# A six-stage decoder on one core: the scan's fourth block weighed by two engines in turn, the relative values stored with the query innermost, and a ring of four weight buffers for the routed experts

## The chip, the core and the metric

The program runs on one core of a Trainium2 chip. It uses TensorE (PE, with its weight loads PEld), VectorE (DVE), ScalarE (ACT), GpSimd (POOL) and SyncE (SP, which issues DMAs). The metric is the device time of one execution in microseconds (us). Three executions of the kernel before took 1932.01, 1932.48 and 1936.26 us; the median is 1932.48 us.

## What is computed

The reference adds six residual layers to an input of 8 sequences of 256 tokens and 128 features, all in float32. The change touches the first three:

```
x = x + mamba(layernorm(x))        # 256 channels, 64 states per channel, a scan over 256 tokens
x = x + cross(layernorm(x), ctx)   # 16 heads of 64, relative keys and values, two more streams
x = x + experts(layernorm(x))      # one shared expert, the best 2 of 7 routed experts, 512 wide
x = x + channel_attention(...); x = x + autocorrelation(...); x = x + quantised_mlp(...)
```

The core of the first layer, for each state j of 64:

```
h = h * exp(delta * A[:, j]) + (delta * u) * B[j]    # per token, in order of time
y = y + h * C[j]
```

In the second layer the output gets `attn @ rel_v[dist]`, where `dist` is the clipped distance of a query and a key. Only the first 92 queries see distances that differ from the last one, so the kernel computes this term apart for 92 queries. In the third layer every token goes to two experts, and each expert is `down(silu(gate x) * (up x))`.

## The kernel before

The stages run one after the other, with a barrier between them.

**The scan (first stage).** The tokens are split in four quarters of 512 tokens, two channel halves side by side, so a tile is 128 channels x 1024. Each quarter runs 64 steps, one for each state j; n counts all 256 steps. A step passes through all engines:

- SP fetches row j of B, broadcast to 128 partitions. POOL multiplies it with `du` into `bx` (`weigh`, line 288), into one of two buffers.
- ACT makes the decay, two exponentials (`decays`, line 374), into one of two PSUM pairs.
- DVE scans (line 511) into one of two state buffers.
- PE turns the state's four blocks of 128 tokens (`turn_state`, line 616): blocks 2 and 3 first ("upper"), then 0 and 1 ("lower"), 8 transposes into two banks.
- The turned blocks are weighed by C: ACT weighs blocks 2, 0 and 1 into `hc` (`weigh_c`, lines 384 and 388). DVE weighs block 3 and adds it to a running total `y_last` in the same instruction (`add_last`, line 502).
- PE adds blocks 0 and 1 (line 625), and block 2 (line 626, 256 columns), into the bank pair y (`add_up`).

Each engine's queue is in order. On DVE it is scan n, then `add_last` of step n - 1. On ACT it is the decay of step n, then the weighing of step n - 2. On PE it is `turn_state` of step n, then `add_up` of step n - 1. The upper transposes of step n wait for scan n, for ACT's block 2 of step n - 1 (`upper_weighed`) and for DVE's `add_last` of step n - 1 (`last_added`), since both read the bank that they write. At a quarter's end ACT copies the sums (`copy_y`, line 396, 768 columns), PE turns them back (`turn_y`), DVE gates and PE projects them. This is woven into the first steps of the next quarter; after the fourth quarter it stands alone.

**The relative values (end of the second stage).** For each of 92 queries, two matmuls (line 1275) leave 64 columns (8 batches x 8 head pairs) in PSUM. ACT and DVE in turn copy groups of eight queries to `near`, which is laid out as 92 queries x 64 (lines 984 and 1099). Then 16 matmuls of 368 columns (4 batches x 92 queries, line 1285) apply the output projection. Float32 matmuls stand in the profile as two instructions each. Their moving operand is read across the queries, in steps of 64 floats.

**The routed experts (third stage).** The 22 groups of 256 gathered rows ("slots") run in order. POOL fetches the 786 KB of weights of slot i with an indirect DMA into `w_routed`, a ring of three (`fetch_weights`, line 1411). PE turns the rows (line 1662), runs gate and up (`slot_gate_up`, line 1673), and down (`slot_down_y`, line 1683). Its order is: rows of slot i + 2, gate and up of slot i + 1, down of slot i. ACT and DVE make the hidden values between. POOL then scatters the result with two more indirect DMAs (line 1430). The fetch for slot i + 3 waits until down of slot i is done, since it writes the same buffer.

Of the kernel before, what the change touches and what calls it, by code (L numbers as in the profile page):

```python
# [13 lines left out]
ALU = mybir.AluOpType  # L14
ACT = mybir.ActivationFunctionType
AX_X = mybir.AxisListType.X

P = 128
# [108 lines left out]
def mamba_stage(nc, io, x_res):  # L127
# [18 lines left out]
    with ExitStack() as ctx:  # L146
# [27 lines left out]
        hc = sb("hc", [P, HC_DEEP, 3 * DI])  # L174
        y_last = sb("y_last", [P, 2, DI])
        y_t = sb("y_t", [P, 3 * DI])
# [22 lines left out]
        def c_col(quarter, i, j):  # L199

            return c_cols[:, quarter * BLOCKS + i, bass.ds(j, 1)]

# [92 lines left out]
        def _(act):  # L295
# [83 lines left out]
            def weigh_c(quarter, j, n, slot):  # L379
# [4 lines left out]
                nc.scalar.activation(hc[:, slot, 2 * DI:3 * DI], turned_block(2), ACT.Identity,  # L384
                                     scale=c_col(quarter, 2, j)).then_inc(upper_weighed, 1)
# [6 lines left out]
            def copy_y(quarter):  # L392
# [3 lines left out]
                nc.scalar.activation(y_t[:], banks[:, y_bank:y_bank + 2, :].rearrange("p a n -> p (a n)")[:, 0:3 * DI],  # L396
# [18 lines left out]
        def _(dve):  # L415
# [76 lines left out]
            def add_last(quarter, j, n):  # L492

                quarter, j = before(quarter, j)
# [3 lines left out]
                if isinstance(j, int) and j == 0:  # L498
                    ins = nc.vector.tensor_scalar(total, turned_block(3), c_col(quarter, 3, j), None, ALU.mult)
                else:  # L500
                    dve.wait_ge(last_added, n)
                    ins = nc.vector.scalar_tensor_tensor(out=total, in0=turned_block(3), scalar=c_col(quarter, 3, j),  # L502
                                                         in1=total, op0=ALU.mult, op1=ALU.add)
                ins.then_inc(last_added, 1)
# [26 lines left out]
            def dve_step_of(quarter, j, n, slot):  # L531
# [7 lines left out]
                if not (isinstance(n, int) and n == 0):  # L539
                    add_last(quarter, j - 1, n - 1)  # L540
# [4 lines left out]
            add_last(QUARTERS - 1, NS - 1, QUARTERS * NS - 1)  # L545
# [4 lines left out]
        def _(pe):  # L550
# [56 lines left out]
            def turn_state(n, slot):  # L607

                pe.wait_ge(scanned, n + 1)
                for blocks, free, done in (((2, 3), (upper_weighed, last_added), upper_turned),  # L610
                                           ((0, 1), (lower_weighed,), lower_turned)):
                    for sem_free in free:
                        after(pe, sem_free, n)
# [7 lines left out]
            def add_up(n, slot, start=False, stop=False):  # L621
# [4 lines left out]
                nc.tensor.matmul(banks[:, y_bank + 1, 0:DI], ident[:], hc[:, slot, 2 * DI:3 * DI], start=start, stop=stop)\  # L626
                    .then_inc(summed, 1)

            def turn_y(quarter):
# [6 lines left out]
                pe.wait_ge(last_added, (quarter + 1) * NS)  # L636
# [1840 lines left out]
```

## Time and profile before

| What | Value |
|---|---|
| median of three executions | 1932.48 us (1932.01 to 1936.26) |
| the profiled execution, its own time | 1931.8 us |
| span of its trace | 1929.9 us |
| busy over the whole span | PE 85%, DVE 70%, ACT 66%, PEld 62%, POOL 57% |
| scan stage, 86 to 768 us of the span | 256 steps |
| relative values, 1287 to 1334 us | 20.1 us of it in the 16 matmuls of line 1285 |
| slots of the routed experts, 1412 to 1548 us | 22 slots |

The busy shares are means over stages with quite different limits. The stage to which a row belongs is read from its start time, counted in us from the span's start. An "idle" figure in brackets is the engine's idle time just before the instruction, with the instruction that ended it.

### The profile page before, as it was taken

The page shows a single profiled execution, that of the slowest core. Times are in us where ns is not written, and L with a number is a line of the kernel's source. Part 1 is how long each engine was busy: PE and PEld are TensorE (multiplying, and loading weights), DVE is VectorE, ACT ScalarE, POOL GpSimd, SP SyncE. Part 2 cuts the span into 40 slices and gives each one's busy share as a digit, 9 for nine tenths or more (in the row PEclk, how much of TensorE's full clock was granted, in tenths as well). Part 3 has the DMA queues.
Part 4 walks back from the last instruction along what each step waited for, and adds up shares of the span by engine and source line. Part 5 has one row for each costly group of instructions (what it writes and reads, how often), then busy time and mean ns, then how long its engine had stood idle before and what let it go on. Part 6 is the DMA issues. An engine that isn't in the chain of part 4 may idle for free. (4 is left out here: it accounts for less than half of the span.)

```text
span 1929.9 us, 33918 instructions
## 1 busy us (share of the span) xinstructions
PE 1632.5 (85%) x8992; PEld 1198.2 (62%) x8992; DVE 1357.9 (70%) x2384; ACT 1274.0 (66%) x3960; POOL 1094.0 (57%) x1227
## 2 busy tenths in 40 slices
PE   5699989989999999689999999998879937997824
PEld 2465565556556555478888888885568825665612
DVE  6899989999999999446666666652423354665477
ACT  4689989998998998347777777752212236776223
POOL 1289979998998997125565555651534442332024
PEclk9599999999999999899999999998989968998956
DMA  1133323332333332310000000102145424342000
GB/s 42 49 94 102 103 85 102 103 101 89 103 102 92 100 102 72 121 35 8 6 4 9 8 7 6 39 2 83 56 142 175 149 74 80 68 84 65 0 19 22
DMA packets 73756, 130.46 MB, mean 68 GB/s; under 512 B 10163, under 2 KB 32827, under 8 KB 72107
## 3 DMA queue, kind: packets, MB, share of 16 engines
q1 hardware_dynamic: 68040, 106.81, 19.1%
q0 software_dynamic: 5600, 22.30, 3.4%
q8 instruction: 48, 0.79, 0.2%
q14 instruction: 68, 0.56, 0.1%
HBM read 117.69 MB, written 14.29 MB: 68 GB/s over the span
## 5 line engine op out<-in xcount | busy, mean ns | idle before, releaser
L288 POOL TENSOR_TENSOR m_work<-m_du,m_b_rows 128x1024 f32<-128x1024 f32 x256 | 605.4, 2365 | 140.6 <-DVE m_work L511 69.9
L511 DVE TENSOR_TENSOR_SCAN m_work<-m_banks,m_work 128x1024 f32<-128x1024 f32 x256 | 581.7, 2273 | 3.2 <-ACT m_banks L374 2.8
L374 ACT ACTIVATE m_banks<-m_delta,m_a_neg 128x510 f32<-128x510 f32 x512 | 332.7, 683 | 32.9 <-DVE m_work L511 1.8
L616 PE MATMUL m_banks<-m_ident,m_work 128*128 128x128 f32 x2048 | 276.2, 279 | 72.0 <-DVE m_y_last L502 51.0
L616 PEld LDWEIGHTS m_banks<-m_ident,m_work 128*128 128x128 f32 x2048 | 224.4, 143 | 161.1 <-DVE m_work L511 112.0
L963 ACT ACTIVATE c_e_b<-c_banks,c_nmax 128x77 f32<-128x77 f32 (+2 forms) x768 | 243.4, 342 | 74.0 <-DVE c_nmax L1066 73.0
L625 PE MATMUL m_banks<-m_hc,m_ident 128*128 128x512 f32 x512 | 263.2, 596 | 0.4
L875 POOL TENSOR_TENSOR c_e_b<-c_e_b,c_z_inv 128x154 f32<-128x154 f32 (+2 forms) x384 | 170.2, 475 | 162.1 <-DVE c_z_inv L1075 160.2
L388 ACT ACTIVATE m_hc<-m_banks,m_c_cols 128x256 f32<-128x256 f32 x512 | 213.2, 469 | 1.0 <-PE m_banks L616 0.8
L626 PEld LDWEIGHTS m_banks<-m_hc,m_ident 128*128 128x128 f32 x512 | 97.6, 191 | 122.9 <-issue 122.9
L963 ACT ACTIVATION_READ_ACCUMULATOR c_e_b<-c_banks,c_nmax 128x1 f32 x768 | 164.6, 214 | 0.0
L1066 DVE TENSOR_REDUCE c_nmax<-c_banks 128x2 f32<-128x154 f32 (+2 forms) x384 | 104.7, 329 | 72.1 <-PE c_banks L1234 66.4
L626 PE MATMUL m_banks<-m_hc,m_ident 128*128 128x256 f32 x512 | 152.7, 380 | 0.0
L1817 ACT ACTIVATE h_e_b<-h_banks,h_nmax 128x256 f32<-128x256 f32 x256 | 119.1, 470 | 49.6 <-DVE h_nmax L1855 45.4
L1896 PE MATMUL h_banks<-h_e_b,h_q_heads 128*128 128x256 f32 x512 | 140.1, 397 | 6.1 <-POOL h_q_heads L1798 1.2
L1855 DVE TENSOR_REDUCE h_nmax<-h_banks 128x2 f32<-128x512 f32 x128 | 88.3, 691 | 74.5 <-PE h_banks L1906 74.5
L1261 PE MATMUL c_banks<-c_at_b,c_v_b 128*128 128x256 f32 x512 | 133.2, 383 | 1.4 <-DVE c_at_b L1089 0.8
L384 ACT ACTIVATE m_hc<-m_banks,m_c_cols 128x256 f32<-128x256 f32 x256 | 118.8, 464 | 21.8 <-PE m_banks L616 21.3
L502 DVE SCALAR_TENSOR_TENSOR m_y_last<-m_banks,m_c_cols,m_y_last 128x256 f32<-128x256 f32 x252 | 114.2, 453 | 10.3 <-ACT m_hc L384 10.1
L1896 PEld LDWEIGHTS h_banks<-h_e_b,h_q_heads 128*128 128x128 f32 x512 | 88.2, 192 | 32.7 <-POOL h_q_heads L1798 24.1
L1798 POOL TENSOR_TENSOR h_q_heads<-h_q_t,h_z_inv 128x16 f32<-128x16 f32 x128 | 27.9, 219 | 128.9 <-DVE h_z_inv L1850 77.1
L1261 PEld LDWEIGHTS c_banks<-c_at_b,c_v_b 128*128 128x128 f32 x512 | 87.2, 190 | 12.1 <-DVE c_at_b L1089 5.3
(396 smaller groups left out, 2830.9 us busy)
## 6 DMA issues: line engine op xcount, KB each, us to landing
m_b_rows<-m_b_scratch SPq DMA_DIRECT2D x256, 256.0 KB, 3.1
h_v_stack<-h_piece_scratch SPq DMA_DIRECT2D x24, 192.0 KB
h_k_stack<-h_piece_scratch SPq DMA_DIRECT2D x72, 64.0 KB
c_weights<-in_c_weights SPq DMA_DIRECT2D x1, 3072.0 KB, 12.0
h_piece_scratch<-h_pieces SPq DMA_DIRECT2D x8, 384.0 KB, 2.8
e_x_sorted<-in_e_fill SPq DMA_DIRECT2D x1, 2838.0 KB
e_rows<-e_x_sorted SPq DMA_DIRECT2D x22, 129.0 KB, 2.2
e_y_back<-e_y_pairs SPq DMA_DIRECT2D x8, 256.0 KB, 5.1
```

What stands on the lines that cost most here:

```text
L288: nc.gpsimd.tensor_tensor(bx[slot % 2].rearrange("p (k n) -> p k n", k=CT), du[:, :, cols], over_k(b_rows[:, slot, :]), ALU.mult).then_inc ...
L374: ins = nc.scalar.activation(time(decay[slot % 2])[:, 2 * k:2 * k + 2, 1:], time(delta[:, k, cols])[:, :, 1:], ACT.Exp, scale=a_neg[:, k, ...
L388: ins = nc.scalar.activation(hc[:, slot, i * DI:(i + 1) * DI], turned_block(i), ACT.Identity, scale=c_col(quarter, i, j))
L511: nc.vector.tensor_tensor_scan(state[slot], decay[slot], bx[slot], 0.0, ALU.mult, ALU.add)\
L616: ins = nc.tensor.transpose(turned_block(i)[:, k * P:(k + 1) * P], state[slot % 2][:, k * QUARTER + i * P:k * QUARTER + (i + 1) * P], iden ...
L625: nc.tensor.matmul(banks[:, y_bank, :], ident[:], hc[:, slot, 0:2 * DI], start=start, stop=stop)
L626: nc.tensor.matmul(banks[:, y_bank + 1, 0:DI], ident[:], hc[:, slot, 2 * DI:3 * DI], start=start, stop=stop)\
L875: ins = nc.gpsimd.tensor_tensor(e_b[:, n % DEEP, :, k0:k1], e_b[:, n % DEEP, :, k0:k1], bcast(z_inv[:, n % DEEP, :, seg], k1 - k0), ALU.mult)
L963: ins = nc.scalar.activation(e_b[:, n % DEEP, a, k0:k1], s_bank[n % 2][:, a, k0:k1], ACT.Exp, bias=nmax[:, n % DEEP, a, seg:seg + 1], accu ...
L1261: ins = nc.tensor.matmul(o_bank[pair % 2][:, m % 2, :], v[:, kt, pair * P:(pair + 1) * P], at_b[:, m % 2, kt, :], start=(kt == 0), stop=(k ...
L1817: ins = nc.scalar.activation(e_b[:, n % DEEP, a, :], s_bank[n % DEEP][:, a, :], ACT.Exp, bias=nmax[:, n % DEEP, a:a + 1], accum_out=z_sum[ ...
L1896: ins = nc.tensor.matmul(y_bank[b % 2], q_heads[:, a, m, :], e_b[:, n % DEEP, a, :], start=(m == 0 and a == 0), stop=(m == H - 1 and a == 1))
```

## The change

**In the scan,** block 3 of the turned state is weighed by turns. In the even steps, except j = 0, DVE adds it to `y_last` as before. In the odd steps and at j = 0, ACT weighs it into `hc`, which becomes 4 x 256 wide, and PE adds blocks 2 and 3 together, 512 columns. DVE then runs `add_last` only after an odd scan; the upper transposes of an even step no longer wait for DVE. At a quarter's end, `copy_y` copies 1024 columns, and `turn_y` turns block 3 from both sums, 20 instructions for 16.

```
-                nc.scalar.activation(hc[:, slot, 2 * DI:3 * DI], turned_block(2), ACT.Identity,
-                                     scale=c_col(quarter, 2, j)).then_inc(upper_weighed, 1)
+                for i in (2,) if on_vector(j, slot) else (2, 3):
+                    ins = nc.scalar.activation(hc[:, slot, i * DI:(i + 1) * DI], turned_block(i), ACT.Identity,
+                                               scale=c_col(quarter, i, j))
+                ins.then_inc(upper_weighed, 1)
...
-                if not (isinstance(n, int) and n == 0):
+                if slot == 1 and not (isinstance(j, int) and j == 1):
                     add_last(quarter, j - 1, n - 1)
...
-                    for sem_free in free:
-                        after(pe, sem_free, n)
+                    after(pe, free, n)
+                    if done is upper_turned and slot % 2 == 1 and not first:
+                        pe.wait_ge(last_added, n)
...
-                nc.tensor.matmul(banks[:, y_bank + 1, 0:DI], ident[:], hc[:, slot, 2 * DI:3 * DI], start=start, stop=stop)\
-                    .then_inc(summed, 1)
+                width = 2 * DI if start or slot % 2 == 1 else DI
+                nc.tensor.matmul(banks[:, y_bank + 1, 0:width], ident[:], hc[:, slot, 2 * DI:2 * DI + width],
+                                 start=start, stop=stop).then_inc(summed, 1)
...
+                for k in range(CT):
+                    nc.tensor.matmul(banks[:, y_bank + k, 3 * P:4 * P], y_last[:, quarter % 2, k * P:(k + 1) * P],
+                                     ident[:], start=False, stop=False)
```

DVE in the settled loop of a quarter, with the semaphores that each row waits for. Before, two steps (the row of line 511 is the scan, that of 502 is `add_last`):

```order
L509 REGISTER_ALU [waits m_lower_turned]
L511 SCALAR_TENSOR_TENSOR m_work<-m_banks,m_work 128x1024 [waits m_bx_ready,m_decay_ready]
L502 ISA [waits m_last_added,m_upper_weighed,m_upper_turned]
L502 SCALAR_TENSOR_TENSOR m_y_last<-m_banks,m_c_cols,m_y_last 128x256
L509 REGISTER_ALU [waits m_lower_turned]
L511 SCALAR_TENSOR_TENSOR m_work<-m_banks,m_work 128x1024 [waits m_bx_ready,m_decay_ready]
L502 ISA [waits m_last_added,m_upper_weighed,m_upper_turned]
L502 SCALAR_TENSOR_TENSOR m_y_last<-m_banks,m_c_cols,m_y_last 128x256
```

The same place now (516 is the scan, 508 is `add_last`):

```order
L516 SCALAR_TENSOR_TENSOR m_work<-m_banks,m_work 128x1024 [waits m_bx_ready,m_decay_ready]
L514 REGISTER_ALU [waits m_lower_turned]
L516 SCALAR_TENSOR_TENSOR m_work<-m_banks,m_work 128x1024 [waits m_bx_ready,m_decay_ready]
L508 ISA [waits m_last_added,m_upper_weighed,m_upper_turned]
L508 SCALAR_TENSOR_TENSOR m_y_last<-m_banks,m_c_cols,m_y_last 128x256
```

One of the two `add_last` is gone from the pair of steps. ACT in the same loop, the odd step of a pair, before (374 is the decay, 384 weighs block 2, 388 weighs blocks 0 and 1):

```order
L374 ACTIVATE m_banks<-m_delta,m_a_neg 128x2x255
L374 ISA
L374 ACTIVATE m_banks<-m_delta,m_a_neg 128x2x255
L124 REGISTER_ALU
L384 ISA
L384 ACTIVATE m_hc<-m_banks,m_c_cols 128x256
L388 ISA
L388 ACTIVATE m_hc<-m_banks,m_c_cols 128x256
L388 ISA
L388 ACTIVATE m_hc<-m_banks,m_c_cols 128x256
```

and now (378, 389 and 394 are the same three):

```order
L378 ACTIVATE m_banks<-m_delta,m_a_neg 128x2x255
L378 ISA
L378 ACTIVATE m_banks<-m_delta,m_a_neg 128x2x255
L124 REGISTER_ALU
L389 ISA
L389 ACTIVATE m_hc<-m_banks,m_c_cols 128x256
L389 ISA
L389 ACTIVATE m_hc<-m_banks,m_c_cols 128x256
L394 ISA
L394 ACTIVATE m_hc<-m_banks,m_c_cols 128x256
L394 ISA
L394 ACTIVATE m_hc<-m_banks,m_c_cols 128x256
```

The odd step has a sixth activation. The even step has five as before.

**In the relative values,** the same memory is seen as 64 x 92, with the query innermost (`rv_rows`). The copies read PSUM in steps of 64 floats and write runs of eight, and the 16 matmuls read runs of 92 floats.

```
+        rv_rows = near_flat.rearrange("p (a i) -> p a i", i=NEAR)
...
-                nc.scalar.activation(near[:, i:i + k, :], pj[0].rearrange("p (i a) -> p i a", a=BP)[:, 0:k, :], ACT.Copy)\
+                nc.scalar.activation(rv_rows[:, :, i:i + k], pj[0].rearrange("p (i a) -> p a i", a=BP)[:, :, 0:k], ACT.Copy)\
...
-                                           near[:].rearrange("p i (b a) -> p b a i", a=PAIRS)[:, 4 * c:4 * c + 4, pair, :],
+                                           rv_rows.rearrange("p (b a) i -> p b a i", a=PAIRS)[:, 4 * c:4 * c + 4, pair, :],
```

**In the routed experts,** the ring of gathered weights has four places for three, while the ring of rows keeps three.

```
-                after(pool, slot_down, i - RING + 1)
+                after(pool, slot_down, i - W_RING + 1)
...
-            fetch_weights(1)
-            fetch_weights(2)
+            for i in range(1, W_RING):
+                fetch_weights(i)
             for i in range(GROUPS):
-                if i + RING < GROUPS:
-                    fetch_weights(i + RING)
+                if i > 0 and i - 1 + W_RING < GROUPS:
+                    fetch_weights(i - 1 + W_RING)
```

POOL at the start of the slots, before (the scatter of the rows, then fetches of weights and scatters of results):

```order
L1417 DMA e_x_sorted<-e_xn,e_place_i 5632x129 x16
L1411 DMA e_w_routed<-in_e_routed,e_w_row 128x1536 x3
L1430 DMA e_y_pairs<-e_y_rows,e_back 9728x128 x2
L1411 DMA e_w_routed<-in_e_routed,e_w_row 128x1536
L1430 DMA e_y_pairs<-e_y_rows,e_back 9728x128 x2
```

and now:

```order
L1426 DMA e_x_sorted<-e_xn,e_place_i 5632x129 x16
L1420 DMA e_w_routed<-in_e_routed,e_w_row 128x1536 x3
L1439 DMA e_y_pairs<-e_y_rows,e_back 9728x128 x2
L1420 DMA e_w_routed<-in_e_routed,e_w_row 128x1536
L1439 DMA e_y_pairs<-e_y_rows,e_back 9728x128 x2
```

The rows stand alike, but the three together were the fetches for slots 1, 2 and 3, the third of them behind the wait for down of slot 0. Now that third one has no such wait, and each later fetch, still of slot i + 3, waits for down of slot i - 1, which the scatter ahead of it has awaited already.

## Rows read from the trace of the kernel before

**Rows 1.** Window of the scan: length, busy us by engine, PE clock, DMA share, GB/s.

```profile
86.00:768.00 682.00, 619.87 (x3164) 403.59 (x3164) 665.58 (x517) 622.72 (x1279) 603.23 (x256) 0.99 0.31 97
```

**Rows 2.** Groups by line, settled steps: busy us, mean ns, idle before, releaser.

```profile
L511 DVE TENSOR_TENSOR_SCAN m_work<-m_banks,m_work 128x1024 f32<-128x1024 f32 x52 | 118.1, 2271 | 0.0
L374 ACT ACTIVATE m_banks<-m_delta,m_a_neg 128x510 f32<-128x510 f32 x102 | 66.3, 681 | 7.2
```

**Rows 3.** Timeline of one settled step: start us, length us, engine, line, operation.

```profile
502.23 1.30 ACT L374 ACTIVATE m_banks<-m_delta,m_a_neg 128x510 f32<-128x510 f32 x2
502.28 4.83 POOL L288 TENSOR_TENSOR m_work<-m_du,m_b_rows 128x1024 f32<-128x1024 f32 x2 [0.31 <-DVE m_work L511]
502.39 2.28 DVE L511 TENSOR_TENSOR_SCAN m_work<-m_banks,m_work 128x1024 f32<-128x1024 f32 x1
...
503.46 0.46 ACT L384 ACTIVATE m_hc<-m_banks,m_c_cols 128x256 f32<-128x256 f32 x1
503.52 1.02 PE L625 MATMUL m_banks<-m_hc,m_ident 128*128 128x512 f32 x2
503.83 0.83 ACT L388 ACTIVATE m_hc<-m_banks,m_c_cols 128x256 f32<-128x256 f32 x2
...
504.38 0.59 PE L626 MATMUL m_banks<-m_hc,m_ident 128*128 128x256 f32 x2
...
504.59 0.45 DVE L502 SCALAR_TENSOR_TENSOR m_y_last<-m_banks,m_c_cols,m_y_last 128x256 f32<-128x256 f32 x1
504.97 2.28 DVE L511 TENSOR_TENSOR_SCAN m_work<-m_banks,m_work 128x1024 f32<-128x1024 f32 x1
...
505.19 1.06 PE L616 MATMUL m_banks<-m_ident,m_work 128*128 128x128 f32 x8 [0.21 <-DVE m_y_last L502]
```

**Rows 4.** Timeline where ACT falls behind, first steps of the second quarter.

```profile
281.54 0.83 ACT L388 ACTIVATE m_hc<-m_banks,m_c_cols 128x256 f32<-128x256 f32 x2
...
282.25 1.30 ACT L374 ACTIVATE m_banks<-m_delta,m_a_neg 128x510 f32<-128x510 f32 x2
```

**Rows 5.** Timeline at the first change of quarters: the copy of the sums.

```profile
259.40 0.81 ACT L396 ACTIVATE m_y_t<-m_banks 128x768 f32<-128x768 f32 x1 [1.58 <-PE m_banks L626]
```

**Rows 6.** One tile's lines: count, ns min/median/max, starts, forms.

```profile
L1285 PE MATMUL c_banks<-c_near,c_w_o x32: 797/797/837, 1309.8 to 1329.0; 128*128 128x368 f32 x32
L984 ACT ACTIVATE c_near<-c_banks x6: 597/597/598, 1289.0 to 1308.3; 128x512 f32<-128x512 f32 x6
L1099 DVE COPY c_near<-c_banks x6: 425/691/692, 1291.0 to 1309.2; 128x512 f32<-128x512 f32 x5, 128x256 f32<-128x256 f32 x1
L1151 PE MATMUL c_banks<-c_xn_t,c_weights x32: 472/472/821, 803.0 to 821.4; 128*128 128x368 f32 x32
L948 ACT ACTIVATE c_rel<-c_banks x12: 380/593/594, 838.2 to 849.9; 77x512 f32<-77x512 f32 x11, 77x256 f32<-77x256 f32 x1
L1043 DVE COPY c_rel<-c_banks x12: 408/686/689, 838.2 to 849.9; 77x512 f32<-77x512 f32 x11, 77x256 f32<-77x256 f32 x1
```

**Rows 7.** Timeline of the slots, first rows to last gate and up.

```profile
1404.69 0.96 POOL L1411 DMA_INDIRECT e_w_routed<-in_e_routed,e_w_row  x1 [0.30 <-issue]
...
1412.10 0.69 PE L1662 MATMUL e_banks<-e_ident,e_rows 128*128 128x128 f32 x2 [2.25 <-DMA e_rows<-e_x_sorted]
...
1417.65 3.62 PE L1673 MATMUL e_banks<-e_rows_t,e_w_routed 128*128 128x256 f32 x16
...
1453.98 0.98 POOL L1411 DMA_INDIRECT e_w_routed<-in_e_routed,e_w_row  x1 [2.24 <-ACT e_y_rows L1456]
1454.55 3.69 PE L1673 MATMUL e_banks<-e_rows_t,e_w_routed 128*128 128x256 f32 x16 [1.17 <-DVE e_back L1558]
...
1460.09 3.62 PE L1673 MATMUL e_banks<-e_rows_t,e_w_routed 128*128 128x256 f32 x16
...
1538.18 3.69 PE L1673 MATMUL e_banks<-e_rows_t,e_w_routed 128*128 128x256 f32 x16
```

**Rows 8.** The weights' tile: issue to landing of the 22 fetches.

```profile
DMA to landing us min/median/max: 5.2/5.4/7.2
```

More of the change, by code:

```diff
@@ L201, in c_col, with on_vector @@
             return c_cols[:, quarter * BLOCKS + i, bass.ds(j, 1)]
+        def on_vector(j, slot):
+            return slot % 2 == 0 and not (isinstance(j, int) and j == 0)
         loaded = sem("loaded")
@@ L497, in add_last @@
                 dve.wait_ge(upper_weighed, n + 1)
-                if isinstance(j, int) and j == 0:
-                    ins = nc.vector.tensor_scalar(total, turned_block(3), c_col(quarter, 3, j), None, ALU.mult)
-                else:
[L501 to L504, printed above, removed]
+                if isinstance(j, int) and j == 2:
+                    nc.vector.tensor_scalar(total, turned_block(3), c_col(quarter, 3, j), None, ALU.mult)\
+                        .then_inc(last_added, 3 if quarter == 0 else 4)
+                else:
+                    dve.wait_ge(last_added, n - 1)
+                    nc.vector.scalar_tensor_tensor(out=total, in0=turned_block(3), scalar=c_col(quarter, 3, j),
+                                                   in1=total, op0=ALU.mult, op1=ALU.add).then_inc(last_added, 2)
             def scan(n, slot):
@@ L605, in _, with turn_state @@
             pe.wait_ge(c_copied, 1)
-            def turn_state(n, slot):
+            def turn_state(n, slot, first=False):
                 pe.wait_ge(scanned, n + 1)
-                for blocks, free, done in (((2, 3), (upper_weighed, last_added), upper_turned),
-                                           ((0, 1), (lower_weighed,), lower_turned)):
-                    for sem_free in free:
-                        after(pe, sem_free, n)
+                for blocks, free, done in (((2, 3), upper_weighed, upper_turned), ((0, 1), lower_weighed, lower_turned)):
+                    after(pe, free, n)
+                    if done is upper_turned and slot % 2 == 1 and not first:
+                        pe.wait_ge(last_added, n)
                     for i in blocks:
@@ L635, in turn_y @@
                     nc.tensor.matmul(banks[:, y_bank + k, :], skip_diag[:, k, :], u[:, k, cols], start=True, stop=False)
-                pe.wait_ge(last_added, (quarter + 1) * NS)
+                pe.wait_ge(last_added, (quarter + 1) * NS - 1)
+                for k in range(CT):
+                    nc.tensor.matmul(banks[:, y_bank + k, 3 * P:4 * P], y_last[:, quarter % 2, k * P:(k + 1) * P],
+                                     ident[:], start=False, stop=False)
                 for i in range(BLOCKS):
                     for k in range(CT):
-                        src = y_last[:, quarter % 2, k * P:(k + 1) * P] if i == 3 else \
-                            y_t[:, i * DI + k * P:i * DI + (k + 1) * P]
-                        ins = nc.tensor.matmul(banks[:, y_bank + k, i * P:(i + 1) * P], src, ident[:],
+                        ins = nc.tensor.matmul(banks[:, y_bank + k, i * P:(i + 1) * P],
+                                               y_t[:, i * DI + k * P:i * DI + (k + 1) * P], ident[:],
                                                start=False, stop=(i == BLOCKS - 1))
@@ L664, in _ @@
                     add_up(n0 - 1, (n0 - 1) % HC_DEEP, stop=True)
-                turn_state(n0 + 1, 1)
+                turn_state(n0 + 1, 1, first=True)
                 if quarter > 0:
@@ L1098, in _ @@
                 dve.wait_ge(rv_done, i // 8 + 1)
-                nc.vector.tensor_copy(near[:, i:i + k, :], pj[1].rearrange("p (i a) -> p i a", a=BP)[:, 0:k, :])\
+                nc.vector.tensor_copy(rv_rows[:, :, i:i + k], pj[1].rearrange("p (i a) -> p a i", a=BP)[:, :, 0:k])\
                     .then_inc(rv_copied[1], 1)
@@ L1367, in experts_stage @@
             "gu_done", "silu_done", "h_done", "down_done", "y_added"))
-        w_loaded, row_loaded = ([sem(f"{n}{i}") for i in range(RING)] for n in ("w_loaded", "row_loaded"))
+        w_loaded = [sem(f"w_loaded{i}") for i in range(W_RING)]
+        row_loaded = [sem(f"row_loaded{i}") for i in range(RING)]
         y_stored = [sem(f"y_stored{i}") for i in range(Y_RING)]
```

22 lines of the change are left out of this document (10 added, 12 removed).

## The prediction

> **What bounds the kernel now.** I read the page for the stages first, then three views: the timeline of one settled scan step, the lines of the `near` tile, and the timeline of the slots. The three parts of the change lie in three stages with barriers between, so their gains add. Start times below are read from the rows; a difference of two starts on one engine is what an instruction costs there when nothing waits, since ends overlap with the next start.
>
> *Scan.* The window holds 256 steps in 682 us [rows 1]. Of the 255 gaps between scan starts on the timeline, 223 are 2.57 or 2.58 us: two scans start at 502.39 and 504.97 [rows 3]. There DVE never idles [rows 2]: the scan holds it for 2.20 us (502.39 to 504.59), `add_last` for 0.38 (504.59 to 504.97). DVE is the bound. ACT is close behind. Its decay starts at 502.23, block 2 follows after 1.23, block 0 after another 0.37 [rows 3]; where ACT is late and waits for nothing, the pair of blocks 0 and 1 holds it for 0.71 (281.54 to 282.25) [rows 4]. That makes 2.31 us of work in 2.57; the rest is idle, 7.2 us in 51 steps as the profile counts it [rows 2].
>
> *Relative values.* The 32 matmul instructions with steps of 64 floats take 797 ns each; 32 of the same shape, 368 columns in four runs of 92, take 472 [rows 6]. The first ones run alone on PE, for 20 us.
>
> *Slots.* Gate and up start at 1417.65 in slot 1 and at 1538.18 in slot 21, so 20 slots take 120.5 us, 6.03 each. The slot from 1454.55 to 1460.09, in which PE issues without a pause, takes 5.54. Ahead of it PE idled 1.17 us [rows 7]. The releaser named there is DVE's `e_back`, but that belongs to a slot further on. What this slot needs besides is its weights, and their fetch needs 5.4 us to land, at times 7.2 [rows 8]. The fetch of a slot is issued after down of three slots before; 1453.98 is such a start, for slot 8 [rows 7]. With some 0.8 us (an estimate: the fetch hears of down through a semaphore and pays 0.30 of issue [rows 7]) from down's end to the issue, the weights come about 6.2 us after it, and PE would want them after 5.8 (two slots' work without one down and the rows). So the weights are a little late in most slots.
>
> **Scan, part by part.** Work of each engine in a pair of steps, now:
> - DVE: 2 x 2.20 + 0.38 = 4.78 us (5.15 before).
> - ACT: 2 x 2.31 + 0.37 for block 3 of the odd step = 4.99 us.
> - POOL: two products, one merged row of 4.83 us with their gap [rows 3], so about 4.93 with the gap after. It is also in a loop with the scan: a product may start when the scan two steps back has ended. Scan 2.28, product 2.37, and the two handoffs (0.13 to 0.2 each): 4.9 to 5.05 for two steps.
> - PE: the transposes 0.9 (an estimate from 1.06, less the drain of the last), blocks 0 and 1 0.86 (503.52 to 504.38), block 2 half of that, 0.43; in the odd step now 0.86 as it is 512 columns wide. Sum 2 x 1.76 + 0.43 + 0.86 = 4.81 us.
>
> ACT becomes the bound, at about 5.0 us a pair instead of 5.15, or 2.50 a step. Is its work fed in time? Block 2 of step n waits for PE's upper transposes, and those of step n + 1 for ACT's blocks 2 and 3 of step n. Between them ACT has blocks 0 and 1 and a decay to do, 0.71 + 1.23 = 1.94 us. PE hears of an end in 0.15 (504.59 + 0.45 to 505.19), and for half of the eight transposes, 1.06 long in all [rows 3], I estimate 0.65 with their drain. So about 1.1 us of cover is left; block 3 costs what ACT itself spends on it. If this cover were gone, the pair would grow by what is missing. The odd transposes still wait for `add_last` on DVE; behind that PE instruction stand the lower transposes and `add_up`, and ACT waits for them, but DVE is 0.2 us ahead per pair.
>
> Gain in settled steps: 223 x (2.573 - 2.50) = 16 us. Against that, each of the three changes of quarters and the end pay: 256 more columns in the copy, 0.81 / 3 = 0.27 [rows 5], block 3 of j = 0 on ACT 0.37, the last sum 0.43 wider, four more turning matmuls 4 x 0.11. That is 1.5 us four times, 6 us, for all of this stands in one line from copy to gate. I add 1.5 us because the pipeline has to settle again in alternating steps. **Scan: -8.5 us.** Bounds: 4.96 a pair with half these costs gives -14; a pair that keeps 0.1 us of handoff (5.09) gives 0.
>
> **Relative values.** 32 x (0.797 - 0.472) = 10.4 us by durations. By starts it is 20.06 us less half of that, about 9.9, since 368 columns at the rate of blocks 0 and 1 (512 columns in 0.43 [rows 3]) are 0.31. The copies change their pattern too: they read in steps of 64 floats and write runs of eight. `rel`, copied from PSUM earlier in this stage, has this same pattern, and takes 593 ns on ACT and 686 on DVE, against 597 and 691 of the present copies [rows 6]. Cost nothing. PE fills a group in 1.9 us, so a copy twice as long would still be hidden, except the last. **-9.9 us**, bounds -8 to -10.4.
>
> The Trainium skill, page "SBUF — State Buffer", section "SBUF: two separate sides", says that PSUM has 8-byte cachelines and that a non-contiguous pattern there slows matmuls. Applied to the copies, which now read PSUM so, this would speak against the change. Were each last copy doubled, the sum would lose some 0.5 us by that rule; the rows of `rel` show no such price for ACT and DVE.
>
> **Routed experts.** The fetch of slot i + 3 now stands behind the scatter of slot i - 1 and waits for no later event. After down of slot i - 1 come, as I estimate, 0.6 us of copy and 0.8 to POOL's start, then two scatters and the fetch at 1.28 each (0.98 with 0.30 between): it is issued some 4 us after down of i - 1 and lands near 9.4 (5.4) or 11.2 (7.2 [rows 8]). PE wants it 5.54 + 5.8 = 11.3 us after. So the wait goes in nearly all slots, and PE's own 5.54 is next. 20 x (6.03 - 5.54) = 9.8 us. At the start, the fetch for slot 3 now follows that for slot 2 (1404.69) at once, while PE still awaits the second block of rows until 1412.10 [rows 7]. I take 0.8 us for that, between 0 and 3. **-9.0 us**, bounds -5 (late landings remain half the time) to -10.5.
>
> The Trainium skill, "DMA: Bandwidth & Descriptors", section "Queues, rings and completion order", says that each DMA engine goes round-robin between the queues that have work. By this rule rows and weights share the engines at the start, and the early fetch can only delay the rows there. The sum would be 0.8 us better without it.
>
> **Sum.** 8.5 + 9.9 + 9.0 = 27.4 us off the profiled execution's 1931.8: 1904.4. The median lies 0.7 above that execution: 1905.1 us.
>
> **Rivals.**
> - *The scan gains nothing* (14%). ACT pays 0.13 us of waiting in each step as it does now [rows 2, 3], besides its 4.99: 5.25 a pair at worst, 5.1 to 5.2 if only some steps wait. For it: the POOL loop lies within 0.1 us of ACT's sum, so two engines can take turns in waiting. Against it: ACT then has its inputs early. The changes of quarters still cost 6: between 1912 and 1920, 1916 at a loss of 2.5 in the scan.
> - *The fetch stays late* (8%). Behind two scatters on the same queue, weights land 2 us later than now. Then half the slots still wait: 1909 to 1913.
> - *Slower than before* (2%). Place: the upper transposes of an even step, which wait for ACT's second instruction. If PE and ACT then hand over in one line (0.15 + 0.65 + 0.13 + 0.83 on ACT, with the decay of 1.23 pushed behind), every odd step loses its 1.1 us of cover and more. It decides from 5.26 a pair: 111 pairs x 0.115 + 6 eats the 18.9 us of the other two parts. At 5.4 the time is 1948.
> - *The change doesn't do what it says* (4%): the matmuls of 368 columns stay at 0.62 us because something other than the step slows them: 1915.
>
> **How the numbers follow.** The forecast has 72%, 1897 to 1912 by its own bounds. 1905.1 is its time. The range must take in most of the first rival and the ends of the unknown handoffs: 1896 to 1917. A measurement tells 0.2% (3.9 us) from no change: faster by more has 0.95, within it 0.03, slower 0.02.
>
> **What would show it.** Right: settled gaps between scans that alternate and average 2.50, ACT's idle before the decay gone, DVE idle before some scans; line 1285's successor at 0.31 us a start and some 10 us in all; no idle before gate and up, 5.5 us a slot. Wrong: gaps that average 2.57 or more with ACT idle, named as waiting for PE or DVE; gaps in the changes of quarters that grow by more than 2 us each; fetches that land after 7 us; a first slot that starts later than 1412.6 - 18.

## The result, and the profile after

The changed kernel takes 1902.66 us (median of 4 runs, 1900.22 to 1906.08), against 1932.24 for the kernel before: a ratio of 0.9844 (95% interval 0.9821 to 0.9866). It is 29.6 us faster; 27.4 were forecast, and 1905.1 us with the range 1896 to 1917. The profiled execution took 1900.22 us, its span is 1898.4, 31.5 less than before. Piece by piece in the two traces, from start to start; a stage ends with its last instruction:

| Piece | before | after | measured | forecast |
|---|---|---|---|---|
| scan, first to last scan start | 679.08 | 667.69 | -11.4 | |
| last scan to the stage's end | 15.29 | 16.65 | +1.36 | -8.5 with the row above |
| 16 matmuls of the relative values | 20.06 | 10.13 | -9.9 | -9.9 |
| rest of the cross-attention | 531.00 | 529.12 | -1.9 | 0 |
| experts up to gate and up of slot 1 | 83.50 | 82.85 | -0.65 | +0.8 |
| 20 slots | 120.53 | 108.95 | -11.6 | -9.8 |
| last slot to the stage's end | 25.48 | 25.09 | -0.4 | 0 |
| the three stages behind | 365.3 | 369.0 | +3.7 | 0 |
| ahead of the scan | 86.50 | 85.75 | -0.75 | 0 |

All three terms are there, two of them larger than forecast. The stages behind the change lost 3.7 us in this pair of profiles.

*The scan.* The window answering [rows 1]: length, busy us by engine with instructions, granted clock, DMA share, GB/s. Then a settled stretch of 102 us.

```profile
85.50:757.00 671.50, 659.17 (x3183) 406.21 (x3184) 635.84 (x386) 642.73 (x1411) 597.79 (x255) 0.99 0.32 99
477.00:579.00 102.00, 102.00 (x494) 61.77 (x493) 101.12 (x62) 102.00 (x227) 95.90 (x42) 1.00 0.36 105
```

In the second line ACT (the fourth busy figure) is full and DVE (the third) no longer quite. PE (the first) stands as full too, but the ends of its instructions are modelled by the profile. The groups by line in the same 102 us, answering [rows 2]; columns are busy us, mean ns of one, idle before and releaser:

```profile
L516 DVE TENSOR_TENSOR_SCAN m_work<-m_banks,m_work 128x1024 f32<-128x1024 f32 x42 | 95.0, 2285 | 0.9
L378 ACT ACTIVATE m_banks<-m_delta,m_a_neg 128x510 f32<-128x510 f32 x83 | 59.8, 823 | 0.0
```

ACT's idle before the decay, 7.2 us in [rows 2], is gone. DVE's idle of 0.9 us in 42 steps has no releaser named, so these rows alone don't say which engine is the bound; the runs below that change ACT's work do. One pair of steps on the timeline (start, length), answering [rows 3]:

```profile
504.06 1.44 ACT L378 ACTIVATE m_banks<-m_delta,m_a_neg 128x510 f32<-128x510 f32 x2
...
505.30 0.59 ACT L389 ACTIVATE m_hc<-m_banks,m_c_cols 128x256 f32<-128x256 f32 x1
...
505.65 0.96 ACT L394 ACTIVATE m_hc<-m_banks,m_c_cols 128x256 f32<-128x256 f32 x2
...
506.37 1.44 ACT L378 ACTIVATE m_banks<-m_delta,m_a_neg 128x510 f32<-128x510 f32 x2
506.62 4.58 DVE L516 TENSOR_TENSOR_SCAN m_work<-m_banks,m_work 128x1024 f32<-128x1024 f32 x2
...
507.59 0.97 ACT L389 ACTIVATE m_hc<-m_banks,m_c_cols 128x256 f32<-128x256 f32 x2
...
508.30 0.99 ACT L394 ACTIVATE m_hc<-m_banks,m_c_cols 128x256 f32<-128x256 f32 x2
...
509.04 1.44 ACT L378 ACTIVATE m_banks<-m_delta,m_a_neg 128x510 f32<-128x510 f32 x2
```

From start to start ACT pays 1.24, 0.35, 0.72, 1.22, 0.71, 0.74: 4.98 for the pair, with no pause between. The line of 389 with x2 is blocks 2 and 3 of an odd step. The gaps between scan starts alternate, 2.21, 2.78, 2.29 and 2.69 around this pair, which is 4.983 a pair on average over the quarters' settled parts (5.146 before).

*The relative values.* The 16 matmuls on PE's timeline, before and after:

```profile
1309.77 20.06 PE L1285 MATMUL c_banks<-c_near,c_w_o 128*128 128x368 f32 x32 [0.58 <-issue]
```

```profile
1297.08 10.13 PE L1293 MATMUL c_banks<-c_near,c_w_o 128*128 128x368 f32 x32 [0.58 <-issue]
```

The tile's lines answering [rows 6]: ns min/median/max, first and last start.

```profile
L1293 PE MATMUL c_banks<-c_near,c_w_o x32: 472/472/548, 1297.1 to 1306.7; 128*128 128x368 f32 x32
...
L992 ACT ACTIVATE c_near<-c_banks x6: 597/597/597, 1276.3 to 1295.6; 128x512 f32<-128x512 f32 x6
L1107 DVE COPY c_near<-c_banks x6: 425/692/693, 1278.3 to 1296.6; 128x512 f32<-128x512 f32 x5, 128x256 f32<-128x256 f32 x1
```

The matmuls fell from 797 to 472 ns, and the copies with the new pattern cost what the old ones did (597 and 691 in [rows 6]).

*The slots.* The timeline answering [rows 7]; 1420 is the weights' fetch, 1671 the turning of the rows, 1682 gate and up.

```profile
1386.75 1.09 PE L1671 MATMUL e_banks<-e_ident,e_rows 128*128 128x128 f32 x4 [7.71 <-DMA e_rows<-e_x_sorted]
...
1388.01 6.33 PE L1682 MATMUL e_banks<-e_rows_t,e_w_routed 128*128 128x256 f32 x16 [0.17 <-DVE e_back L1567]
...
1399.85 3.62 PE L1682 MATMUL e_banks<-e_rows_t,e_w_routed 128*128 128x256 f32 x16
...
1403.59 0.98 POOL L1420 DMA_INDIRECT e_w_routed<-in_e_routed,e_w_row  x1 [0.30 <-issue]
...
1405.31 3.62 PE L1682 MATMUL e_banks<-e_rows_t,e_w_routed 128*128 128x256 f32 x16
```

From 1399.85 to 1405.31 a slot takes 5.46, and no gate and up after the first has an idle time ahead of it. The 20 slots from slot 1 to slot 21 as windows, before and after (length, then PE's busy time):

```profile
1417.65:1538.18 120.53, 112.18 (x680) 101.03 (x679) 38.09 (x81) 31.76 (x60) 55.36 (x57) 1.00 0.50 164
```

```profile
1394.39:1503.34 108.95, 108.95 (x681) 100.69 (x679) 38.17 (x81) 31.74 (x60) 54.45 (x56) 1.00 0.52 174
```

Before, PE idled 8.35 us in them, now not at all; a slot takes 5.45 on average. The fetch follows the scatters at once ("issue", 0.30).

### The profile page after: what moved, and what is told of

Same layout as the page of the kernel before. It is cut to its first block and busy times, and to the rows that moved or that the text cites. A ratio compares the mean times of both kernels' runs of the same rounds, so it can differ in the third digit from the quotient of the medians.

```text
span 1898.4 us, 33773 instructions
## 1 busy us (share of the span) xinstructions
PE 1661.9 (88%) x9006; PEld 1202.3 (63%) x9008; DVE 1327.6 (70%) x2252; ACT 1293.7 (68%) x4092; POOL 1088.0 (57%) x1227
## 5 line engine op out<-in xcount | busy, mean ns | idle before, releaser
L378 ACT ACTIVATE m_banks<-m_delta,m_a_neg 128x510 f32<-128x510 f32 x512 | 361.9, 801 | 1.2 <-DVE m_work L516 1.2
L394 ACT ACTIVATE m_hc<-m_banks,m_c_cols 128x256 f32<-128x256 f32 x512 | 242.5, 587 | 0.0
L389 ACT ACTIVATE m_hc<-m_banks,m_c_cols 128x256 f32<-128x256 f32 x388 | 194.5, 575 | 23.7 <-PE m_banks L620 23.7
L631 PE MATMUL m_banks<-m_hc,m_ident 128*128 128x512 f32 (+1 forms) x512 | 208.7, 489 | 0.0
L1097 DVE COPY c_at_b<-c_banks 128x512 f32<-128x512 f32 x128 | 86.4, 675 | 0.0
```

The costliest lines, as they stand in the source:

```text
L378: ins = nc.scalar.activation(time(decay[slot % 2])[:, 2 * k:2 * k + 2, 1:], time(delta[:, k, cols])[:, :, 1:], ACT.Exp, scale=a_neg[:, k, ...
L389: ins = nc.scalar.activation(hc[:, slot, i * DI:(i + 1) * DI], turned_block(i), ACT.Identity, scale=c_col(quarter, i, j))
L394: ins = nc.scalar.activation(hc[:, slot, i * DI:(i + 1) * DI], turned_block(i), ACT.Identity, scale=c_col(quarter, i, j))
L631: nc.tensor.matmul(banks[:, y_bank + 1, 0:width], ident[:], hc[:, slot, 2 * DI:2 * DI + width], start=start, stop=stop).then_inc(summed, 1)
```

## The experiments

**The three parts, each alone on the kernel before** (each is its own hunks of the diff shown above).

> Kernel before with the scan's part alone. Theory: the three parts lie in stages with barriers between and add; the trace of the changed kernel gives the scan -10.0 us from its first to its end (last scan start minus first 679.1 to 667.7, then 1.35 later to the stage's end). So about 1922 us, a ratio of 0.9948, with settled pairs of 4.985 us. Rival: some of the scan's gain is lost again in the stages behind it, because their clock or their transfers fall otherwise (the changed kernel's two stages behind the experts took 4 us longer than before although nothing in them was touched): then the stages behind show it here too, and the time is 1924 to 1927.

Measured: 1923.15 us, ratio 0.9950 (0.9935 to 0.9966); the kernel before took 1934.20 beside the three. The scan starts span 669.7 us, 2.0 more than in the changed kernel, as two of its three changes of quarters hold the dip of the clock told in the last section. The settled pair is 4.983; the three stages behind take 366.9. The ratio is the theory's; the rival is taken up below.

> Kernel before with the relative values' part alone. Theory: the 32 matmuls take 10.1 us instead of 20.1 and nothing else moves: 1932.2 - 9.9 = 1922.3 us, ratio 0.9949. Rival: the stage gained 11.8 in the changed kernel, 1.9 of it ahead of these matmuls; if that belongs to this part, 1920.4 and the stretch ahead of them is shorter here too; if it doesn't, that stretch is as before.

Measured: 1924.61 us, ratio 0.9953 (0.9939 to 0.9968). The stretch ahead of the matmuls is as before to 0.4 us, so the 1.9 us in the table are not shown to be of this part. In this profile the matmuls take 11.82 us, not 10.13; first the timeline of PE, then the window around them (PE busy first, granted clock third from the end):

```profile
1308.97 11.82 PE L1286 MATMUL c_banks<-c_near,c_w_o 128*128 128x368 f32 x32 [0.58 <-issue]
```

```profile
1308.00:1320.00 12.00, 11.42 (x38) 6.83 (x35) 0.42 (x1) 0.56 (x2) 0.00 (x0) 0.86 0.00 0
```

The granted clock is 0.86 there and 1.00 in the same place of the changed kernel. So this part is worth 9.9 us, or 8.2 where the lower clock falls into it.

> Kernel before with the fourth place for weights alone. Theory: 20 slots at 5.46 instead of 6.03 give -11.5, the start of slot 0 changes by less than 1, so 1920 to 1921.5 us, ratio 0.994. Rival: the 2 us that the experts gained ahead of slot 0 in the changed kernel are of this part too (the early fetch of slot 3's weights): then slot 0 starts 76.5 us after the stage's start instead of 78.4, and the time is 1918 to 1919. If instead the early fetch delays the rows, slot 0 starts later than 78.4.

Measured: 1921.52 us, ratio 0.9938 (0.9922 to 0.9954). PE's gate and up in slots 1, 2 and 21:

```profile
1417.34 3.62 PE L1674 MATMUL e_banks<-e_rows_t,e_w_routed 128*128 128x256 f32 x16
1422.80 3.62 PE L1674 MATMUL e_banks<-e_rows_t,e_w_routed 128*128 128x256 f32 x16
...
1526.29 3.62 PE L1674 MATMUL e_banks<-e_rows_t,e_w_routed 128*128 128x256 f32 x16
```

1417.34 to 1526.29 is 108.95, as in the changed kernel. With three places the 20 slots took 120.5, 120.0 and 123.0 us in three profiles, with four or five 108.95 to 109.02 in eleven. Slot 0 starts 79.1 us after the stage's start (78.4, 79.0 and 78.9 with three places), so the 2 us that the changed kernel gained there are not shown to be of the fetch. From the stage's start to slot 1 the profiles with three places show 83.5, 84.1 and 84.5 us, the changed kernel 82.9 and, in its second profile, 84.5; this run shows 84.0. The early fetch neither helps nor delays by an amount that these runs can tell.

The three ratios add to 1 - 0.0159 = 0.9841. The changed kernel once more, beside the kernel before:

> The changed kernel itself once more, with more rounds. The three parts alone gave ratios of 0.9950, 0.9953 and 0.9938 to the kernel before. Theory (they add, nothing lost or won between stages): 1 - 0.0050 - 0.0047 - 0.0062 = 0.9841. Rival (the stages behind lose 4 us only where all three parts are in): 0.986.

Measured: 1901.67 us, ratio 0.9851 (0.9833 to 0.9868). The kernel before took 1932.23 beside it. The sum lies in the interval, and so does the rival's 0.986; the three stages behind, 368.0 us in this profile, decide it no better. They take 366.9, 367.2 and 368.3 with one part alone and between 368.0 and 372.1 in the other runs with all parts. The kernel before, 365.3 in its one profile, is the lowest of them all. Whether 1 or 2 of these us are of the change stays open.

**What bounds the changed scan.** The kernels from here to the later copy were executed once each, so they are compared by the stretch of the trace that they change, not by their whole time.

```
-                for i in (2,) if on_vector(j, slot) else (2, 3):
+                for i in (2, 3) if isinstance(j, int) and j == 0 else (2,):
...
-                width = 2 * DI if start or slot % 2 == 1 else DI
+                width = 2 * DI if start else DI
```

> Changed kernel, in which block 3 of the odd steps (but j = 0) is neither weighed nor added up, on no engine: that part of the sum is left out. ACT then has 4.62 us of work a pair, DVE 4.78, PE 4.38. Theory (ACT bounds the changed scan, next to it is GpSimd's loop of scan, product and two handoffs, 4.9 to 5.05 worked out from the trace of before): a pair goes from 4.985 to about 4.90, and the scan ends 9 us earlier. Rival 1 (GpSimd's loop already bounds): a pair stays at 4.98. Rival 2 (the loop is no bound): DVE's 4.78 shows, 23 us earlier.

Measured: 4.915 us a pair, the scan 655.8 us from first to last start. DVE and POOL on the timeline of two steps:

```profile
498.88 2.29 DVE L516 TENSOR_TENSOR_SCAN m_work<-m_banks,m_work 128x1024 f32<-128x1024 f32 x1
499.08 4.68 POOL L292 TENSOR_TENSOR m_work<-m_du,m_b_rows 128x1024 f32<-128x1024 f32 x2 [0.30 <-DVE m_work L516]
...
501.53 4.61 DVE L516 TENSOR_TENSOR_SCAN m_work<-m_banks,m_work 128x1024 f32<-128x1024 f32 x2
...
503.90 2.36 POOL L292 TENSOR_TENSOR m_work<-m_du,m_b_rows 128x1024 f32<-128x1024 f32 x1 [0.15 <-DVE m_work L516]
```

The scan that starts at 501.53 waits for the product that ended just before, and the product at 503.90 waits for that scan: scan 2.29, product 2.365, handoffs of 0.13 each way make 4.915. That is GpSimd's loop, and it sets this run, 0.07 under the 4.98 of the changed kernel. As ACT and PE both have less to do here, this run alone doesn't tell which of the two bounds the changed kernel.

```
-                for i in (2,) if on_vector(j, slot) else (2, 3):
-                    ins = nc.scalar.activation(hc[:, slot, i * DI:(i + 1) * DI], turned_block(i), ...
+                for i, to in ((2, 2),) if on_vector(j, slot) else ((2, 2), (3, 4), (3, 3)):
+                    ins = nc.scalar.activation(hc[:, slot, to * DI:(to + 1) * DI], turned_block(i), ...
```

> Changed kernel, in which ScalarE weighs block 3 of the odd steps twice (the first copy goes to columns that nobody reads), 0.36 us more ScalarE work a pair, nothing more for any other engine. Theory (ScalarE's own work, 4.985 us a pair, bounds the changed scan): a pair takes 5.34, the scan some 44 us longer than the changed kernel's 667.7. Rival (ScalarE only waits in turn with GpSimd's loop and is not full): the pair grows by less than 0.2.

Measured: 5.353 us a pair, the scan 713.5 us (45.8 longer). Only ACT got more to do, and what it got shows in full: ACT is the bound.

```
-        bx, state = ([w[:, i * HALF:(i + 1) * HALF] for i in range(2)] for w in work[1:3])
+        bx = [w[:, i * HALF:(i + 1) * HALF] for w in work[0:2] for i in range(2)]
+        state = [work[2][:, i * HALF:(i + 1) * HALF] for i in range(2)]
...
-                after(pool, scanned, n - 1)
+                after(pool, scanned, n - 3)
```

> Changed kernel with four places for GpSimd's products instead of two, so that a product waits for the scan four steps back and GpSimd's loop of scan, product and two handoffs (4.915 us in the run without block 3 in odd steps) is gone. Theory (ScalarE bounds): a pair stays at 4.98, the scan's 667.7 moves by less than 2 us. Rival (the two bounds wait for each other): a pair falls to 4.90 to 4.95, 4 to 9 us.

Measured: 4.984 a pair, the scan 667.70 us, to 0.01 that of the changed kernel (each with the dip in one change of quarters). GpSimd's loop plays no part at this balance.

**What bounds the slots now.**

> Changed kernel with five places for weights instead of four. Theory (the slots of the changed kernel are TensorE's own 5.45 us, weights come in time): 20 slots take 108.95 us as with four places, within 0.2. Rival (late landings still cost): less than 108.5.

Measured (`W_RING` 5 for 4): gate and up of slots 1 and 21 on PE's timeline,

```profile
1394.24 3.62 PE L1682 MATMUL e_banks<-e_rows_t,e_w_routed 128*128 128x256 f32 x16
...
1503.19 3.62 PE L1682 MATMUL e_banks<-e_rows_t,e_w_routed 128*128 128x256 f32 x16
```

are again 108.95 us apart. A fifth place brings nothing; the slots are PE's own work.

**A finer share between ACT and DVE.** Block 3 goes to ACT in three of eight steps, to DVE in five; the loops are unrolled eight times for it, and an add raises `last_added` by its distance from the last one.

```
+    PHASES, VECTOR_STEPS = 8, (0, 2, 3, 5, 6)
...
-            return slot % 2 == 0 and not (isinstance(j, int) and j == 0)
+            return slot in VECTOR_STEPS and not (isinstance(j, int) and j == 0)
```

First with the four places of the run before last, then without:

> Changed kernel with block 3 of three in eight steps on ScalarE (instead of four) and of five in eight on VectorE, and four places for GpSimd's products. ScalarE's sum per pair is 4.62 + 0.75 x 0.365 = 4.89, VectorE's 4.40 + 1.25 x 0.38 = 4.88, GpSimd's 4.73, TensorE's 4.7. Theory (each engine's own sum is what bounds it): a pair at 4.89 to 4.92, the scan 7 to 10 us shorter than 667.7. Rival (irregular steps make ScalarE and VectorE wait for each other, as every VectorE add waits for two ScalarE results and the next upper turn for the add): 4.98 or more.

> Changed kernel with block 3 of three in eight steps on ScalarE, with the two places for GpSimd's products as they are. With four places a pair took 4.938 us. Theory (GpSimd's loop, 4.915 in the run without block 3 in odd steps, is close to it and irregular steps meet it): 4.95 to 4.98 a pair. Rival (the loop plays no part in it): 4.938.

Measured: 4.938 and 4.949 a pair, the scan 661.4 and 664.0 us. The first is 6.3 us shorter than the changed kernel's scan, but 1.7 of these are the dip, which this run has in none of its changes of quarters and the changed kernel in one. About half of the expected gain a pair is there: the sums of 4.89 and 4.88 are not reached, 0.05 a pair is lost in waiting. The places for the products are worth 0.011 a pair, at the edge of the expectation. Which wait holds the 0.05 was not tried.

**The change of quarters.** In the changed kernel it runs as follows (start, length, idle before):

```profile
255.16 1.02 ACT L402 ACTIVATE m_y_t<-m_banks 128x1024 f32<-128x1024 f32 x1 [1.28 <-PE m_banks L631]
...
256.07 0.83 ACT L389 ACTIVATE m_hc<-m_banks,m_c_cols 128x256 f32<-128x256 f32 x2
...
257.05 1.29 PE L620 MATMUL m_banks<-m_ident,m_work 128*128 128x128 f32 x8 [1.93 <-DVE m_work L516]
...
258.18 1.88 PE L640 MATMUL m_banks<-m_u,m_skip_diag 128*128 128x512 f32 x4
...
258.91 2.29 DVE L516 TENSOR_TENSOR_SCAN m_work<-m_banks,m_work 128x1024 f32<-128x1024 f32 x1 [1.87 <-ACT m_banks L378]
...
262.33 1.22 DVE L524 TENSOR_TENSOR m_u<-m_banks,m_gate 128x1024 f32<-128x1024 f32 x1 [1.13 <-PE m_banks L647]
```

ACT waits 1.28 for the last sums, copies them, and only then weighs blocks 2 and 3 of the new quarter's first step; PE's next transposes, which need that, wait 1.93 (the releaser named is the scan, long done). The decay stands behind both on ACT, and DVE's scan at 258.91 waits 1.87 for it. The two lines on ACT change places:

```
-                if isinstance(j, int) and j == 2 and quarter > 0:
-                    copy_y(quarter - 1)
                 weigh_c(quarter, j - 2, n - 2, (slot - 2) % HC_DEEP)
+                if isinstance(j, int) and j == 2 and quarter > 0:
+                    copy_y(quarter - 1)
```

> Changed kernel, in which ScalarE copies the sums of a finished quarter after, not before, it has weighed the blocks of the next quarter's first step. In the changed kernel's first change of quarters ScalarE waits 1.28 us for the copy's input, TensorE then 1.93 for the weighed blocks. Theory (what a change of quarters costs is the one line of copy, turning, gate, output that all engines wait in, and this wait is in it): each of the three changes gets 1.5 to 2.5 us shorter, 4.5 to 7.5 in all, the settled pair stays 4.983. Rival (the gate's line only starts at the copy and sets the length): less than 1 us in all.

Measured: the first 14 gaps of a quarter hold 7.07 us more than settled ones, three times; in the changed kernel 8.84, 8.84 and 10.53, the last of them with a dip of the clock of 1.7. So each change gets 1.77 shorter, 5.3 in all, as expected. The settled pair is 4.988, not 4.983. The scan is 661.9 us, 5.8 shorter, the dip included. The place on its timeline:

```profile
257.02 1.12 PE L620 MATMUL m_banks<-m_ident,m_work 128*128 128x128 f32 x8
...
257.22 1.13 ACT L402 ACTIVATE m_y_t<-m_banks 128x1024 f32<-128x1024 f32 x1
...
258.40 1.98 PE L640 MATMUL m_banks<-m_u,m_skip_diag 128*128 128x512 f32 x4 [0.26 <-ACT m_y_t L402]
...
259.62 2.29 DVE L516 TENSOR_TENSOR_SCAN m_work<-m_banks,m_work 128x1024 f32<-128x1024 f32 x1 [0.52 <-ACT m_banks L378]
```

ACT's wait for the sums is gone, and so is PE's ahead of the transposes; PE now waits 0.26 for the copy, and DVE 0.52 for the decay.

**All of it together.**

> Changed kernel with block 3 of three in eight steps on ScalarE, four places for GpSimd's products, and the later copy. Theory: 6.3 us from the settled steps (as in the run with the first two) and 4.5 to 7.5 from the changes of quarters, so 0.9841 less 0.0056 to 0.0071: a ratio to the kernel before of 0.977 to 0.9785, some 1888 to 1891 us. Rival (the later copy is worth nothing): 0.981.

Measured: 1891.94 us (1890.09 to 1893.70), ratio 0.9796 (0.9781 to 0.9810), against 0.9851 for the changed kernel in the same comparison, 9.7 us faster. The scan spans 656.1 us, 11.6 less than in the changed kernel, within the 10.8 to 13.8 expected; but the dip's 1.7 is in the 11.6, as it was in the 6.3, so the settled steps and the later copy gave some 9.9. The ratio lies above the expected 0.977 to 0.9785, and the interval just reaches the rival's 0.981; that the later copy is worth something here too is read from the trace, where the changes of quarters hold 6.9, 6.7 and 6.7 us against 8.8, 8.5 and 8.5 without it. In this profile the three stages behind took 372.1 us, 4 more than in the second profile of the changed kernel.

## Why the prediction was right

**The sum.** 27.4 us forecast, 29.6 measured; the time of 1905.1 is 2.4 us above the median. The step that the parts "lie in three stages with barriers between, so their gains add" holds within the intervals: the parts alone add to 0.9841, the whole gave 0.9844 and 0.9851.

**Scan: right in its mechanism, 1.5 us small.** "ACT becomes the bound, at about 5.0 us a pair": 4.983, and the sum of 4.99 from the start-to-start times of [rows 3, 4] holds to 0.01. Doubling one ACT instruction showed it: +0.37 a pair for the 0.37 of the sum. The sum for POOL's loop, "4.9 to 5.05", measured 4.915 once ACT was out of its way, so the first rival's two engines that "take turns in waiting" lay close but cost nothing; four places for the products changed nothing. The term for settled steps was 223 x 0.073 = 16; the 223 gaps from the ninth step of each quarter on gained 17.8. (Of all gaps 235, not 223, are 2.57 or 2.58.) The changes of quarters and the end were put at 7.5, and the other 32 gaps with the end cost 6.36 + 1.36 = 7.7. That agreement is partly luck. A change of quarters free of a clock dip cost 2.0 us in its first eight gaps, where the prediction has 1.5 for wider instructions in one line; that is the edge of its own sign of being wrong, changes "that grow by more than 2 us each". The first quarter's start cost 0.9 and the end 1.4, where it has 1.5 once and 1.5. The kernel before had a dip of 2.2 in its first change, the changed one 1.7 in its last, so the dips nearly cancel. The later copy showed that 1.8 us of a change hang on ACT's order, which the prediction didn't look at; the kernel before has the same order, and what it pays for it there was not tried. The bound of -14 doesn't follow from its own terms: 4.96 a pair gives 223 x 0.093 = 20.7, and with half these costs 16 to 17 are left.

**Relative values: right.** -9.9 forecast, -9.9 in the trace, -9.1 by the ratio of the part alone (0.9953). From start to start an instruction fell from 0.62 us to 0.31, as the rate of blocks 0 and 1 in [rows 3] said. "Cost nothing" for the copies held to 1 ns. The prediction weighed a rule of the Trainium skill on matmuls (page "SBUF — State Buffer", section "SBUF: two separate sides": a non-contiguous pattern in PSUM slows them) against the change. For the copies, which are ACT's and DVE's reads of PSUM in steps, these rows show no such price: 597 and 692 ns.

**Slots: right in its mechanism, 3 to 4 us small.** The stage gained 12.6 us in the trace and 12.0 by the ratio of the ring alone (0.9938), against 9.0. "The wait goes in nearly all slots, and PE's own 5.54 is next": the wait is gone in all, and PE's own slot is 5.45. "Most slots" was too many: before, 10 of the 21 gate and ups after the first had an idle time ahead of them. The step that was mis-sized is that 5.54: it was read from the slot at 1454.55 in [rows 7], which begins after an idle time of 1.17 us, and there the 16 instructions of gate and up take 3.69 instead of 3.62. Twenty times 0.09 is 1.8 of the missing us. Another part is the 0.8 for the start, between 0 and 3 in its bounds: slot 1 starts 84.0 us after the stage's start with the ring alone, 83.5 to 84.5 without, so 0 was the better value. The last 0.4, from the last slot to the stage's end, had no term. The sign "fetches that land after 7 us" came (the slowest of the 22 took 8.5 us, the median 5.2), and no slot after the first had an idle time ahead of it. The sum without the rule of the Trainium skill, page "DMA: Bandwidth & Descriptors", section "Queues, rings and completion order", was better by those 0.8; the runs can't tell a price of sharing from none.

**Not foreseen.** The stages behind, 3.7 us longer in the first pair of profiles and 2.7 in the second. They show the same instructions; what differs between profiles is the granted clock in one of them and a wait for transfers in another (below). And the rest of the cross-attention, 1.9 shorter in both profiles of the changed kernel, but 2.6 shorter with the scan alone and 0.5 with the ring alone.

## What to carry to other kernels

Add up what each engine pays from start to start over a whole period, not from the mean length of an instruction; the engine whose sum is next tells where the gain of a move ends, and here the sum was good to 1% for the changed kernel, with each loop between engines added up too. With the irregular share, 0.05 a pair went to waits that the sums don't hold. Take the price of "one period without the wait" from an instance that neither waits nor follows a wait. Where a pipeline changes phase, look for an engine that stands at a late input while work that others need is behind it in its queue: here two calls in another order gave 5.3 us, about as much as the finer share of work with its four places for the products, 4.6 without the dip.

## What the hardware showed

**The lower clock comes in short stretches, and whether it comes differs between like places.** Two changes of quarters in one profile of the changed kernel: length, busy by engine, granted clock third from the end.

```profile
594.50:598.50 4.00, 4.00 (x12) 1.94 (x11) 2.29 (x1) 3.33 (x8) 2.30 (x2) 0.57 0.42 125
258.10:262.10 4.00, 4.00 (x27) 3.04 (x26) 2.29 (x1) 3.40 (x8) 2.31 (x2) 1.00 0.36 114
```

In the third change of quarters PE did 12 instructions in four microseconds, in the first 27; 0.57 is near the lower level, 1.2 GHz. PE had idled ahead of both, 1.93 us up to 257.05 in the first and 1.38 of the two us up to 594 in the third. Of 27 changes in the nine profiles with the changed scan and the early copy 10 were 1.4 to 2 us longer than the others; in each of these ten the lowest clock over four us is 0.57, in the other 17 it is 1.00 throughout. With the later copy none of six, which at that rate would come by chance in one case of sixteen. With the scan of the kernel before it came in the first change in each of three profiles (0.71, 0.64 and 0.65 from 260 to 264 us) and never the other two. What decides it stays open.

**The clock goes with the spread of one untouched stage, a wait for transfers with that of another.** The stretch between channel attention and the last stage takes 88.1 us at a clock of 0.78 in the first profile of the changed kernel, 85.4 at 0.82 in the second:

```profile
1737.00:1824.00 87.00, 57.89 (x264) 45.00 (x264) 40.98 (x104) 21.99 (x62) 8.57 (x11) 0.78 0.08 27
```

```profile
1740.00:1825.00 85.00, 55.17 (x264) 42.57 (x264) 40.84 (x104) 21.92 (x62) 8.46 (x10) 0.82 0.08 28
```

PE does the same 264 instructions in both, and its busy time differs by the same 2.7 us. Channel attention itself takes 205.8 us in the kernel before, 207.6 and 209.0 in the changed one, and 210.1 with all of it together, and the clock doesn't order these: 0.92, 0.93, 0.91 and 0.92, while the run with block 3 weighed twice takes 206.9 at 0.91. What goes with them, roughly, is how long PE waits for the transfers into `h_k_stack` (us in all, times, longest); before, changed, all of it together:

```profile
PE h_banks L1906 <- DMA h_k_stack<-h_piece_scratch: 11.7, 3, 11.1
```

```profile
PE h_banks L1915 <- DMA h_k_stack<-h_piece_scratch: 14.4, 6, 12.7
```

```profile
PE h_banks L1920 <- DMA h_k_stack<-h_piece_scratch: 15.9, 5, 12.5
```

In the run at 206.9 it is 11.9, in the one at 209.0 it is 14.1. That this wait is the cause, and why it is longer in some executions, is not shown. So a part that saves 4 us has to be read from its own stretch of the trace, not from the total alone.

**Records of a full ACT are longer than its work.** The decay's mean record was 681 ns [rows 2], is 823 where ACT is full, and 897 in the run with block 3 weighed twice, yet two of them hold ACT for 1.22 to 1.27 us each time. So here the records of an engine that has become the bound overstate what one instruction costs; starts don't.
